# A linear-attention and ternary-FFN block on eight cores: another order of work in the first four tiles

### Which function is being tuned?

```python
def attention(x):                       # 16 heads of 16, causal, linear
    q, k = elu(x @ Wq.T) + 1, elu(x @ Wk.T) + 1
    v = x @ Wv.T
    kv, ks = cumsum(k[..., :, None] * v[..., None, :]), cumsum(k)   # over tokens
    return (q @ kv) / clip(q . ks, 1e-6) @ Wo.T

def ternary(W):                         # entries -1, 0, 1
    gamma = mean(abs(W)) + 1e-6
    return sign(W) * minimum(round(abs(W) / gamma), 1)

def ffn(x):
    h = gelu(x @ ternary(W_fc).T)       # 1024 wide
    return layernorm(h, ln_w, ln_b) @ ternary(W_proj).T

x = x + norm(attention(norm(x)))
x = x + norm(ffn(norm(x)))
```

### Which lines change?

- In the front, the copies that make causal_sub and head_rows go from VectorE to ScalarE, the zeroing of both halves of v_pad to GpSimd; VectorE takes the moments of the first two input tiles ahead of the constants that it keeps. W_proj gets a buffer of its own (before it lay in the second half of v_pad).
- TensorE's dummy matmuls in the front are spread differently: 16 at the start (19), 2 and 4 between and behind the first transposes (none), 3 at the end (7).
- In T = 0, the second half of k_sum comes after q_par; the eviction of the second half of v after q_par's second half; the first sum of absolute values ahead of den_rows.
- In T = 1, both thresholds are computed at once; on GpSimd the mask precedes two inverse standard deviations; the compare steps for W_fc come after the product oT; the projection 0 of the next block comes ahead of the output product, and 1, 2 and 3 follow it in a row, with one half of the centring behind them.
- W_proj's compare steps and the split of ln_b go from T = 1 and T = 0 to T = 2, the other half of the centring to T = 2, ahead of the hidden products of tile 0; the sum of the bias to the end of T = 2 and its spreading to T = 3.

The diff, cut to its core (copies that only move, semaphore declarations and unchanged loops are left out):

```diff
-        proj_nat = v_pad[:, 1].rearrange("p r h c -> p (r h c)")
+        proj_nat = sb("proj_nat", [P, FC * D])[:]
...
+            pl.memset(v_pad[:, 0].rearrange("p r h c -> p (r h c)"), 0.0).then_inc(v_pad_clear, 1)
...
+                if b == 0:
+                    pl.memset(v_pad[:, 1].rearrange("p r h c -> p (r h c)"), 0.0).then_inc(v_pad_clear, 1)
...
-                    if not last and T:
+                    if not last and T > 1:
                         inv_std("ln1", t + 1)
-                    if after_front:
+                    if after_front and T > 1:
                         inv_std("ln3", T)
                     reached(pool, num_done, T)
...
                                      ALU.mult).then_inc(pool_masked, 1)
-                    if T == 0:
-                        inv_std("ln1", 1)
-                    if T and not after_front:
+                    if T <= 1:
+                        inv_std("ln1", T + 1)
+                    if T == 1 or T and not after_front:
                         inv_std("ln3", T)
...
-                    if first and t == 1:
-
-                        pool.wait_ge(tern_ready, 4)
-                        pl.memset(v_pad[:, 1].rearrange("p r h c -> p (r h c)"), 0.0).then_inc(v_pad_clear, 1)
...
+            act.wait_ge(consts_ready, 1)
+            for s in range(2):
+                op = copy(causal_sub[s * SUB:(s + 1) * SUB], causal[s * SUB:(s + 1) * SUB, s * SUB:(s + 1) * SUB])
+            op.then_inc(causal_sub_ready, 1)
+            for s in range(2):
...
+            op.then_inc(head_rows_ready, 1)
...
-            v_out(1, bank_g1, 0, 0)
             k_tok_out(0, bank_g0, 0, 0)
             act.wait_ge(q_ready, 1)
             for e in range(2):
                 op = sc.activation(q_par[:, 1, :, :, e], qT[:, 0, 1].rearrange("p (r s t) -> p r s t", r=TB, s=2), ACT.Copy,
                                    scale=parity[:, e:e + 1])
             op.then_inc(q_par_rest, 1)
+            v_out(1, bank_g1, 0, 0)
...
                     blk, b = g + 1, (g + 1) % BPB
+                    if T == 3:
+                        act.wait_ge(bias_spread, 1)
+                        copy(bias_rows[:], bank_s[0][:, 0:D]).then_inc(bias_ready, 1)
                     raw_out(T)
+                    if T == 2:
+                        fc_out(1)
                     if T >= 2:
                         gelu_half(0, T - 2)
...
                     if first and t == 0:
                         k_tok_out(1, bank_x[0], 0, 0)
                         w_o_means()
+                        abs_sums(0, fc_nat, fc_loaded, w_projT[:].rearrange("p c d -> p (c d)"))
...
-                        if r == 1:
-                            kq_out_exp(0, bank_g0, blk)
-                        elif r == 2:
+                        if r == 2:
...
-                            abs_sums(0, fc_nat, fc_loaded, w_projT[:].rearrange("p c d -> p (c d)"))
                             act.wait_ge(abs_summed, 1)
...
                         elif r == 1:
+                            kq_out_exp(0, bank_g0, blk)
                             kq_out_exp(1, bank_s[3], blk)
+                            kq_out_exp(2, bank_s[2], blk)
+                            kq_out_exp(3, bank_s[1], blk)
+                            keep_gelu()
                             fc_out(0)
-                            kq_out_exp(2, bank_s[2], blk)
-                            act.wait_ge(bias_summed, 1)
-                            copy(bias_pair[:], bank_s[0][0:2, 0:D]).then_inc(bias_pair_ready, 1)
-                            fc_out(1)
-                            act.wait_ge(bias_spread, 1)
-                            copy(bias_rows[:], bank_s[0][:, 0:D]).then_inc(bias_ready, 1)
-                            kq_out_exp(3, bank_x[1], blk)
-                            keep_gelu()
...
                             v_out(1, bank_s[3], blk, b)
                             k_tok_out(0, bank_s[2], blk, b)
+                            act.wait_ge(bias_summed, 1)
+                            copy(bias_pair[:], bank_s[0][0:2, 0:D]).then_inc(bias_pair_ready, 1)
...
-            dve.wait_ge(consts_ready, 1)
...
-            for s in range(2):
-                op = ve_.tensor_copy(causal_sub[s * SUB:(s + 1) * SUB], causal[s * SUB:(s + 1) * SUB, s * SUB:(s + 1) * SUB])
-            op.then_inc(causal_sub_ready, 1)
...
-            def cuts(n, bank):
-
-
...
-                ve_.tensor_scalar(gamma[:, n:n + 1], bank[:, 0:1], 1.0 / (F * D), ABSMEAN_EPS,
+            def cuts(bank):
...
+                dve.wait_ge(abs_total, 1)
...
+                dve.wait_ge(cut_step, 1)
+                ve_.tensor_scalar(cut[:, 0], gamma[:], 0.5, None, ALU.mult)
+                ve_.tensor_scalar(cut[:, 1], gamma[:], -0.5, None, ALU.mult).then_inc(cut_step, 1)
+                dve.wait_ge(cut_step, 2)
+
+            def ternary(n, half, nat, tern):
+
+                cols = slice(half * F, (half + 1) * F)
+                below_cut = below[:] if n == 0 else tern[:, cols]
                 reached(dve, tern_ready, 2 * n + half)
...
-            for pair in range(2):
-                first_norms(0, pair)
+            first_norms(0, 0)
+            dve.wait_ge(consts_ready, 1)
+            ve_.tensor_reduce(parity[:], headblock[:].rearrange("p (q e c) -> p e q c", e=2, c=HD)[:, :, :, 0],
+                              axis=AX.X, op=ALU.add).then_inc(consts_ready, 1)
...
+            ve_.tensor_copy(pair_block[:].rearrange("p (e c) -> p e c", e=2),
+                            parity[:].unsqueeze(2).to_broadcast([P, 2, HD])).then_inc(pair_block_ready, 1)
+            ve_.tensor_scalar(centre[:, 0], ident[:], -1.0 / D, None, ALU.add)
+            ve_.tensor_scalar(centre[:, 1], ones[:, 0:P], -1.0 / D, None, ALU.mult).then_inc(centre_ready, 1)
+            first_norms(0, 1)
...
-            sum_k(1, 0, 0)
...
             op.then_inc(q_par_ready, 1)
+            sum_k(1, 0, 0)
...
                     if T == 1:
-                        cuts(0, bank_g0)
-                        ternary(0, 0, fc_nat, fc_flat)
+                        cuts(bank_g0)
+                        split_xnT(0, bank_x[0], nblk)
+                        split_xnT(1, bank_x[1], nblk)
...
+                    if T == 2:
+                        ternary(1, 0, proj_nat, proj_flat)
...
-                        for pair in range(2):
-                            first_normalised(1, pair)
-                        ahead_moments(0)
+                        first_normalised(1, 0)
...
-                    if first and t == 1:
-                        ternary(0, 1, fc_nat, fc_flat)
-                        cuts(1, bank_x[0])
...
+                    if T == 0:
+                        first_normalised(1, 1)
+                        ahead_moments(0)
+                    if T == 1:
+                        ternary(0, 0, fc_nat, fc_flat)
...
-                    if first and t == 1:
-                        for half in range(2):
-                            ternary(1, half, proj_nat, proj_flat)
+                    if T == 1:
+                        ternary(0, 1, fc_nat, fc_flat)
+                    if T == 2:
+                        ternary(1, 1, proj_nat, proj_flat)
+                        dve.wait_ge(ln_loaded, 32)
+                        ve_.tensor_copy(ln_b_parts[:, :, 0], ln_b_sb[:]).then_inc(ln_b_hi_ready, 1)
...
-                    if early and r == 0:
-                        split_xnT(0, bank_x[0], nblk)
-                        split_xnT(1, bank_x[1], nblk)
...
+            def total_abs(bank):
+
+                pe.wait_ge(abs_summed, 2)
+                te.matmul(bank[:, 0:2], ones[:, 0:P], abs_sum[:], start=True, stop=True).then_inc(abs_total, 1)
...
-            keep_clock(19, bank_s[0])
+            keep_clock(16, bank_s[0])
...
                     op = te.transpose(bank[:, r * P:(r + 1) * P], xn[:, 0, r, h * P:(h + 1) * P], ident[:])
                     if r == TB - 1:
                         op.then_inc(xnT_done, 1)
+                if r == 1:
+                    keep_clock(2, bank_s[0])
+            keep_clock(4, bank_s[0])
             pe.wait_ge(w_hi_ready, 1)
             project_kq(0, bank_s[0], 0)
...
-            keep_clock(7, bank_s[3])
+            keep_clock(3, bank_s[3])
...
-                if T == 2:
-                    pe.wait_ge(bias_ready, 1)
...
+                            elif j == 1 and T == 2:
+                                pe.wait_ge(kq_halved, 8)
+                            elif j == 0 and T == 3:
+                                pe.wait_ge(bias_ready, 1)
...
+                    if T == 3:
+                        spread_bias()
                     scores(T, g, b, r, after_front)
                     if T >= 3 and not after_front:
...
-                    if T >= 2:
+                    if T >= 3:
                         hidden_half(0, T - 2)
                         hidden_half(1, T - 2)
+                    if T == 2:
+                        centre_fc(1)
...
```

(98 more changed lines are left out.)

### Where does the old version spend its time?

How to read it: one execution, slowest core, us unless ns; L and a number is a source line. 1 busy time by engine, 2 the same in 40 slices (tenths; PEclk the granted TensorE clock), 3 DMA queues, 4 the chain that set the end, 5 groups by cost and what they waited for, 6 DMA issues and landing times.

```text
span 248.3 us, 9618 instructions; the slowest of 8 cores (246.0 to 248.3 us)
## 1 busy us (share of the span) xinstructions
PE 217.2 (87%) x3543; PEld 173.4 (70%) x3543; DVE 188.0 (76%) x426; ACT 139.3 (56%) x285; POOL 115.2 (46%) x211
## 2 busy tenths in 40 slices
PE   7599949589996899999968999999969999999870
PEld 2278536456975778798847788897857887887760
DVE  5769679682799786778988766567997787887774
ACT  2257582077654675759536484779446635536560
POOL 4220243192095454528392335354572553855343
PEclk9979997799999999999985999999976999999997
DMA  5996000000000000000000000000000000000001
GB/s 125 296 294 219 3 1 4 3 1 0 5 0 3 23 6 3 21 5 22 7 21 3 24 4 21 4 3 24 3 24 4 26 6 20 24 4 23 21 22 44
DMA packets 7197, 8.48 MB, mean 34 GB/s; under 512 B 624, under 2 KB 6768, under 8 KB 7152
## 3 DMA queue, kind: packets, MB, share of 16 engines
q1 hardware_dynamic: 6864, 7.61, 10.2%
q10 hardware_dynamic: 288, 0.26, 0.3%
HBM read 5.77 MB, written 2.10 MB: 32 GB/s over the span
## 4 chain that ended last, share of the span: by engine, by line
PE 48%; DVE 20%; issue 13%; ACT 10%; DVEq 4%; POOL 3%; ACTq 1%; POOLq 0%
PE ps L1071 8%; PE ps L1182 7%; PE ps L1211 6%; PE ps L1222 5%; PE ps L1405 5%; PE ps L1286 3%; PE ps L1081 3%; DVEq L681 3%; PE ps L1262 3%; PE ps L1103 2%; DVE qk_sum L731 2%; PE ps L1276 2%; ACT q_par L444 2%; DVE uT L837 2%; DVE ln_stats L680 2%
## 5 line engine op out<-in xcount | busy, mean ns | idle before, releaser
L314 POOL TENSOR_TENSOR ln_ve<-ln_mv,eps_col 128x1 f32<-128x1 f32 x40 | 12.9, 322 | 84.8 <-DVE ln_mv L683 84.8
L1222 PE MATMUL ps<-w_projT,uT 128*128 128x256 f32 x240 | 32.1, 283 | 0.6 <-ACT uT L399 0.6
L1222 PEld LDWEIGHTS ps<-w_projT,uT 128*128 128x128 f32 x240 | 29.4, 188 | 2.4 <-issue 2.2
L478 ACT ACTIVATE hid_u<-ps,x_rstd 128x512 f32<-128x512 f32 x30 | 20.6, 687 | 15.5 <-PE ps L1182 15.5
L356 POOL TENSOR_TENSOR probs<-raw,causal_sub 128x512 f32<-128x512 f32 x16 | 20.9, 1308 | 16.2 <-ACT raw L399 16.2
L837 DVE TENSOR_TENSOR uT<-ps,uT 128x512 fp32r<-128x512 f32 x30 | 19.7, 687 | 8.3 <-ACT uT L399 8.1
L503 ACT ACTIVATE hid_sq<-hid_u,hid_neg_mean 128x1024 f32<-128x1024 f32 x15 | 17.3, 1154 | 11.2 <-DVE hid_neg_mean L822 11.2
L1211 PE MATMUL ps<-ident,hid_u 128*128 128x128 f32 x120 | 19.1, 299 | 4.1 <-DVE hid_u L830 3.4
L830 DVE SCALAR_TENSOR_TENSOR hid_u<-hid_u,hid_neg_mean,ln_w_rows 128x512 f32<-128x512 f32 x30 | 21.3, 748 | 1.6
L1405 PE MATMUL ps<-w_oT,oT 128*128 128x256 f32 x64 | 18.7, 419 | 4.1 <-DVE oT L976 3.9
L399 ACT ACTIVATE uT<-ps 128x512 fp32r<-128x512 f32 x30 | 17.1, 596 | 8.2 <-PE ps L1211 7.9
(11 more groups left out here) (166 smaller groups left out, 527.1 us busy)
## 6 DMA issues: line engine op xcount, KB each, us to landing
out<-out_sb SPq DMA_DIRECT2D x16, 128.0 KB, 1.7
x_all<-x SPq DMA_DIRECT2D x3, 512.0 KB, 10.6
hid_u<-w_fc_t SPq DMA_DIRECT2D x1, 1024.0 KB, 10.4
v_pad<-w_proj_t SPq DMA_DIRECT2D x1, 1024.0 KB, 14.0
k_tok<-w_kqv_t SPq DMA_DIRECT2D x3, 256.0 KB, 6.3
ln_w_rows<-ln_w SPq DMA_DIRECT2D x1, 512.0 KB, 9.6
x_all<-x ACTq DMA_DIRECT2D x2, 128.0 KB, 3.6
x_all<-x SPq DMA_DIRECT2D x2, 128.0 KB, 2.6
```

The lines of the kernel that those rows point to most:

```text
L478: sc.activation(hid_of(n)[:, half * HALF_F:(half + 1) * HALF_F], ffn_bank(n)[half], ACT.Gelu, scale=x1_rstd[:, n % 4:n % 4 + 1], accum_out ...
L1222: op = te.matmul(y_out(n), uT_of(n, i)[:, c * P:(c + 1) * P], w_projT[:, c], start=i == 0 and c == 0, stop=i == 1 and c == FC - 1)
```

### How long did it take before?

| | before |
|---|---|
| time, median of 3 (lowest to highest) | 250.34 us (250.06 to 250.39) |
| profiled execution, its own time | 250.12 us |
| its span (slowest of 8 cores) | 248.3 us (246.0 to 248.3) |
| PE busy | 217.2 us, 87% |
| DVE busy | 188.0 us, 76% |
| ACT busy | 139.3 us, 56% |
| POOL busy | 115.2 us, 46% |
| mean granted TensorE clock, core 3 | 0.945 |

### What was predicted before the run?

It took TensorE, busy almost without a gap after the first tiles, as the bound: front -2.7, tile 1 -10.0, tiles 2 and 3 +5.0, sum -7.7, so 250.3 becomes 242.6 us, range 238.0 to 247.5.

### Did it help?

Change in run time: +3.3%.

| | before | after |
|---|---|---|
| time, median of 4 (lowest to highest) | 250.37 us (250.06 to 258.7) | 258.14 us (257.01 to 260.45) |
| profiled execution, its own time | 250.12 us | 260.45 us |
| its span (slowest of 8 cores) | 248.3 us (246.0 to 248.3) | 258.9 us (253.7 to 258.9) |
| mean granted TensorE clock of the 8 cores | 0.945 to 0.961 | 0.837 to 0.851 |

The changed kernel is slower, by a ratio of 1.0326 [1.0255, 1.0397].

A forecast was written before the change was run, and what follows sets the result against it.

The forecast's parts named there:

- Time saved in the first tiles should reach the end whole: Whole kernel: TensorE is almost gapless after the first tiles, so time saved ahead of them stays saved; 7.7 us.
- Full clock in the first projections: Front: dummy matmuls in the gaps before the first projections recover half of 1.6 us lost to low clock; 0.8 us.
- head_rows off VectorE: Front: the four head_rows copies leave the way to the first normalised tile; 1.0 us saved.
- Work taken off tile 1: T = 1: W_proj steps (4.1), bias sum, half of centring and evictions (3.7), TensorE's idle time (2.2) go; 10.0 us saved.
- 5.0 given back in tiles 2 and 3: Tiles 2 and 3: VectorE gets 4.1 us of put-off work and GELU waits for the second centred half; 5.0 us lost.
- 2.7 forecast for the front: Front: head_rows copies 1.0, half of k_sum behind q_par 0.9, dummy matmuls 0.8; 2.7 us saved together.
- 12.7 forecast: Lead at T = 2: the front's 2.7 us and tile 1's 10.0 us, before anything is given back.
- The named way to slower: Tile 2: VectorE limits, GELU of tile 0 and y wait, TensorE's clock falls in gaps; about 252 us; slower 0.07.

### Why was the prediction wrong?

**Main cause.** In every execution of the changed kernel (18 of 18, on three occasions) at least one pair of cores had a mean granted TensorE clock of 0.79 to 0.87, and the slowest core sets the time. In the three of these executions that were traced, such cores stood at 0.81 for about 160 us, mostly from 16 to 20 us on. An execution with such cores is called throttled here, and the other cores undisturbed. The throttled cores of the change took a median of 254.6 us, the undisturbed ones, all in throttled executions too, 241.8: the clock costs 12.8 us, more than the change saves. The kernel before had pairs with mean clocks of 0.80 to 0.88 in about half of its executions (19 of 37 beside the experiments; none of these was traced); it then takes 258.8 us, the change 257.7. So the change is no slower than the kernel before where both are throttled. The measured +3.3% is the change, always throttled, against executions of the kernel before that mostly were not (250.4 us).

**Which part.** The new dummies and the new order from T = 0 on (with the buffer for W_proj that goes with it) must come together. With both, 27 of 27 executions were throttled, also with constants and clearing left on VectorE (9 of 9). With the order but the old dummies it was 5 of 10; with the dummies but the old order 7 of 16; with a buffer of its own for W_proj added to these 8 of 14; all like the kernel before. By these counts neither the dummies alone, the order alone, the dummies with the buffer nor chance accounts for it. What on the chip turns half into all, and which step of the order takes part, stays open.

**Point by point.**

- *"Time saved in the first tiles should reach the end whole", 7.7 us in all.* This is where the prediction failed: it took the clock of the later tiles as given and put the cost of a lower one at nothing. Measured, that cost was 12.8 us on the cores that set the time. On the same work, from the mask of tile 4 to that of tile 10, a throttled core took 87.0 us and an undisturbed core of the same execution 78.8. At the full clock the gain was 5.7 us: the median span of undisturbed cores went from 247.2 to 247.5 us to 241.6 to 241.8. No execution of the change was free of throttled cores, so what its slowest core would take without them was not measured.
- *Full clock in the first projections, forecast as a gain of 0.8 us and nothing else.* The gain is real and larger: the new dummies alone took undisturbed cores from 247.2 to 245.4 us (-1.8), and the change without them has 244.1 where with them it has 241.6 to 241.8 (about -2.4). The price was not in the sum: with the new order they leave no execution unthrottled.
- *head_rows off VectorE, forecast as 1.0 us.* Missed. With constants and clearing put back on VectorE, undisturbed cores took 241.55 us, against 241.8 with the move. The clearing of v_pad moved to GpSimd runs beside the second pair of normalised inputs, which took 2.10 us instead of 0.73, and the first projection started at 12.38 instead of 12.41. With both put back the pair took 0.73 us again, and the first projection started at 12.43. These rows agree with the Trainium skill, page "SBUF — State Buffer", section "🔬 SBUF: two separate sides": it tells of a port pair shared by VectorE and GpSimd, which an instruction of GpSimd, or one of VectorE in a two-port mode, holds for its whole length while the other blocks. Here the pair ended at 10.60 and the clearing at 10.14; no run took the clearing alone away, and none shows the mode of the VectorE instruction.
- *Work taken off tile 1, forecast as 10.0 us, and 5.0 given back in tiles 2 and 3.* The first was right in size at the full clock, the second too small. VectorE's mask of each tile started, in us:

| tile | T = 0 | T = 1 | T = 2 | T = 3 | T = 4 |
|---|---|---|---|---|---|
| before, median of 8 cores | 26.4 | 38.1 | 58.9 | 75.4 | 89.7 |
| change, median of six undisturbed cores | 24.0 | 33.2 | 46.0 | 69.4 | 84.7 |
| change, the fastest of these (core 6) | 23.99 | 33.13 | 45.62 | 67.57 | 81.80 |
| its neighbour, core 7 | 24.00 | 33.15 | 45.64 | 71.02 | 86.50 |
| change, a throttled core | 24.36 | 34.38 | 48.70 | 74.57 | 92.14 |

  The undisturbed cores are 2.4 us ahead at T = 0 (2.7 forecast for the front) and 12.9 at T = 2 (12.7 forecast), so tile 1 gave 10.5. At T = 3 they are 6.0 ahead, at T = 4 4.9, and 5.7 in the end: tiles 2 and 3 gave back 8.0, and nothing more is lost behind them. The throttled core is 10.2 ahead at T = 2, 0.8 at T = 3, and 2.5 behind at T = 4.
- *The named way to slower, VectorE as the limit in tile 2 and TensorE's clock falling in its gaps (252 us).* It happened in part, and by the rows below it accounts for what came back beyond the forecast 5.0. In tile 2 TensorE now waits 1.3 us, from 45.5 to 46.8 us, not for VectorE but for ScalarE, before it centres the second half of W_fc: the eviction of the first half (w_fcT) stands behind a table load for GELU, which took 1.28 us. Cores 6 and 7 of one execution wait alike; core 6 keeps its clock and core 7 falls to half of it. From 48 to 54 us, core 6 and then core 7:

```profile
48.00:54.00 6.00, 5.90 (x154) 4.84 (x152) 2.29 (x3) 3.49 (x9) 0.56 (x1) 1.00 0.01 3
48.00:54.00 6.00, 6.00 (x24) 4.99 (x23) 1.66 (x1) 1.09 (x2) 0.58 (x1) 0.53 0.01 3
```

  Core 7 reaches the mask of T = 3 3.4 us later. Core 6, which kept the full clock, is 13.3 us ahead of the median before at T = 2 and 7.9 at T = 4: it gave back 5.4. The other undisturbed cores of that execution each stood at half the clock for a few us in tiles 1 to 3. But this is a loss of a few us, and the slowest undisturbed core of the change took 246.2 us, less than the median before; the 0.81 that made the time is another fall.

**What the clock did.** With the change, cores 4 and 5 stood at means of 0.849 and 0.859 while 6 and 7, on the same die, had 0.973 and 0.955. In another execution all eight fell to 0.81, and the clock came back after about 160 us, to 0.97 and 0.98 in 2 us windows in which TensorE was busy all the time. The Trainium skill, page "TensorE: Matmul & The Clock Gate", section "Seeing it yourself", states that a peak-current limit takes a whole die to 13/16 once three of its cores run dense matmuls, and holds it there while the load lasts. The level agrees (0.81); the extent and the end do not. Here the measurements decide.

### What carries over to other kernels?

Where all cores run dense matmuls, read the granted clock of every core and count executions before a time is believed: this change was 2.3% faster on undisturbed cores (241.8 us against 247.2 to 247.5) and still lost, because it was throttled every time. Price a denser, warmer start with that risk; judge the work by undisturbed cores, and the kernel by how often it is throttled. And look for new gaps of TensorE wherever work is put off to a later tile: a wait of 1.3 us in tile 2 was followed by half the clock on one core and not on its neighbour. A long clearing on GpSimd is not free beside VectorE work that the first matmuls wait for (2.10 us against 0.73).

### What did the runs show of the hardware that was not expected?

- A granted clock of 0.81, neither of TensorE's two levels (1.2 and 2.4 GHz), on pairs of cores, for about 160 us (16 to 176, 41 to 201), coming back under unbroken load.
- Whether it comes is a matter of the execution: the kernel before had throttled cores in 19 of 37, with times of 258.8 us against 250.2 (medians). In the traces every pair that fell to 0.81 had run the first projections, from 12 to 16 us, at the full clock on both cores; many pairs did so and did not fall.
- Throttled cores of the change ran 5% longer, not the 23% that 1/0.81 would give over the whole span: the stretch is 160 of some 255 us, and within it the same six tiles took a throttled core 10% longer than an undisturbed one (87.0 us against 78.8).
